# One factor of h's inverse block scale, multiplied by GpSimd in place of VectorE

**Profiler page.** How to read it: one execution, slowest core, us unless ns; L and a number is a source line. 1 busy time by engine, 2 the same in 40 slices (tenths; PEclk the granted TensorE clock), 3 DMA queues, 4 the chain that set the end, 5 groups by cost and what they waited for, 6 DMA issues and landing times.

```text
span 2379.7 us, 44220 instructions
## 1 busy us (share of the span) xinstructions
PE 2280.0 (96%) x13378; PEld 1887.0 (79%) x13378; DVE 1937.7 (81%) x3769; ACT 1418.7 (60%) x2948; POOL 1382.4 (58%) x1289
## 2 busy tenths in 40 slices
PE   0699999999999999999999999999999999999998
PEld 0588888888888888888888888888888888888886
DVE  7678888887888888788888888888788888878884
ACT  2556666656666656666656666656666665666662
POOL 5056565565655566655666655565655656665554
PEclk9899999999999999999999999999999999999999
DMA  3000110010110010111001011001011001011000
GB/s 101 16 17 28 35 34 26 17 34 28 34 35 27 18 32 28 35 34 35 17 25 35 28 35 34 26 17 35 29 34 35 25 17 35 28 35 34 25 16 10
DMA packets 63896, 70.91 MB, mean 30 GB/s; under 512 B 4844, under 2 KB 56816, under 8 KB 63600
## 3 DMA queue, kind: packets, MB, share of 16 engines
q1 hardware_dynamic: 61560, 66.80, 9.5%
q10 hardware_dynamic: 2040, 0.54, 0.1%
HBM read 37.97 MB, written 16.78 MB: 23 GB/s over the span
## 4 chain that ended last, share of the span: by engine, by line
PE 72%; DVE 8%; issue 8%; POOL 7%; ACT 4%; DMA 0%; SPq 0%; DVEq 0%; ACTq 0%; POOLq 0%
PE bank L651 16%; PE bank L641 13%; PE bank L759 12%; PE bank L768 8%; PE bank L737 4%; PE bank L749 3%; PE bank L724 2%; PE bank L732 2%; PE bank L707 2%; POOL hv L1195 2%; POOL hv L1190 2%; PE bank L628 1%; PE bank L764 1%; PE bank L697 1%; PE bank L689 1%
## 5 line engine op out<-in xcount | busy, mean ns | idle before, releaser
L759 PE MATMUL bank<-wdown_t,ht 128*128 128x256 f32 (+1 forms) x1536 | 384.7, 392 | 4.0 <-ACT ht L995 1.9
L1503 DVE SCALAR_TENSOR_TENSOR xcs<-xraw,cw,xcs 128x512 f32<-128x512 f32 x480 | 368.6, 806 | 3.8 <-ACT xcs L930 2.8
L1199 POOL TENSOR_TENSOR rg<-rq,minus_half 128x1 f32<-128x1 f32 x128 | 97.9, 765 | 443.3 <-DVE rq L1578 443.3
L759 PEld LDWEIGHTS bank<-wdown_t,ht 128*128 128x128 f32 (+1 forms) x1536 | 271.8, 190 | 81.2 <-issue 49.2
L651 PE MATMUL bank<-wgu_hi,xqt_hi 128*128 128x512 f32 (+1 forms) x768 | 299.5, 390 | 2.2 <-DVE less_sum L1488 1.2
L651 PE MATMUL bank<-wgu_lo,xqt_hi 128*128 128x512 f32 (+1 forms) x768 | 287.2, 374 | 0.0
L651 PE MATMUL bank<-wgu_hi,xqt_lo 128*128 128x512 f32 (+1 forms) x768 | 286.9, 374 | 0.0
L1190 POOL TENSOR_TENSOR hv<-hv,hrs 128x704 f32<-128x704 f32 x128 | 177.7, 1388 | 148.4 <-DVE hrs L1524 144.5
L641 PE MATMUL bank<-u2t_hi,win_hi 128*128 128x512 f32 x576 | 246.2, 427 | 14.2 <-ACT arena L957 7.7
L768 PE MATMUL bank<-wout_t,g 128*128 128x256 f32 x1024 | 252.6, 389 | 0.0
L977 ACT ACTIVATE he<-hv 128x704 bf16<-128x704 f32 x128 | 102.4, 800 | 243.6 <-POOL hv L1190 243.6
(11 more groups left out here) (192 smaller groups left out, 5706.1 us busy)
## 6 DMA issues: line engine op xcount, KB each, us to landing
u_norm<-in_L_attn_u SPq DMA_DIRECT2D x32, 512.0 KB, 3.6
u_in<-in_L_attn_u SPq DMA_DIRECT2D x32, 512.0 KB, 3.5
out<-u_in SPq DMA_DIRECT2D x32, 512.0 KB, 3.0
arena<-xcs SPq DMA_DIRECT2D x96, 128.0 KB, 2.4
arena<-in_L_attn_in_proj_w SPq DMA_DIRECT2D x1, 1152.0 KB
hv<-in_L_ffn_w_down SPq DMA_DIRECT2D x1, 704.0 KB, 9.7
arena<-in_L_ffn_w_gate SPq DMA_DIRECT2D x1, 640.0 KB, 8.4
arena<-in_L_ffn_w_up SPq DMA_DIRECT2D x1, 640.0 KB, 9.9
```

Of the source, the lines that this page charges most:

```text
L759: nc.tensor.matmul(banks[b][:, DIM:2 * DIM], ht[0:w, t % 2, k, :], wdown_t[0:w, k, :], start=(k == 0), stop=(k == FT - 1))
L1503: dve.scalar_tensor_tensor(out=xc[h][:, m, :], in0=xraw[:, m, j:j + BLOCK], scalar=cw[:, m, j:j + 1], in1=xc[h][:, m, :], op0=ALU.mult, op ...
```

**Starting point.**

- median of 3 executions: 2380.61 us
- profiled execution, its time: 2381.41 us
- profiled execution, its span: 2379.7 us
- mean granted clock of TensorE, as a share of full: 0.994
- the scaling on VectorE (L1524): 128 instructions, 185 to 1272 ns, median 188 ns
- first hv multiply on GpSimd (L1190): 177.7 us in 128, 1388 ns each
- second hv multiply on GpSimd (L1195): 195.7 us in 128, 1529 ns each

**Computes.**

```python
def fp4_quant_dequant(x):
    xb = x.reshape(shape[:-1] + (shape[-1] // BLOCK, BLOCK))     # BLOCK = 16
    scale = jnp.max(jnp.abs(xb), axis=-1, keepdims=True) / 6.0
    scale = jnp.maximum(scale, jnp.float32(1e-12))
    xn = xb / scale
    idx = jnp.searchsorted(_MID, jnp.abs(xn))
    q = _GRID[idx] * jnp.sign(xn) * scale
    return q.reshape(shape)
...
gate = fp4_linear(x, w_gate)
y = fp4_linear(x, w_up)
h = jax.nn.silu(gate) * y
return fp4_linear(h, w_down)
```

**Patch.** GpSimd waits for the reciprocal, multiplies the 44 inverse scales of each row by the factor itself, waits for that result, and then multiplies `hv`. VectorE no longer has that instruction nor the wait in front of it. The semaphore that counts the scaling is now raised, and its first credit given, by GpSimd.

```diff
         @blk.gpsimd
...
-            for s in (rstd1_done, rstd2_done, xv_done, xq_done, att_done, ce_done,
+            for s in (rstd1_done, rstd2_done, xv_done, xq_done, hscale_done, att_done, ce_done,
...
             def h_over_scale(at, t):
+                pool.wait_ge(*hrs_done.at(at, t))
+                pool.sem_inc(waited, 1)
+                pool.tensor_scalar(hrs[:, t % 2], hrs[:, t % 2], JUST_BELOW, None, ALU.mult).then_inc(hscale_done.sem, 1)
+                v = hv[:, t % 2].rearrange("p (b e) -> p b e", e=FP4)
                 pool.wait_ge(*hscale_done.at(at, t))
-                v = hv[:, t % 2].rearrange("p (b e) -> p b e", e=FP4)
                 pool.tensor_tensor(v, v, spread(hrs[:, t % 2], HB), ALU.mult).then_inc(hv_done.sem, 1)
...
@@ h_make
                 dve.reciprocal(hrs[:, t % 2], hs[:, t % 2]).then_inc(hrs_done.sem, 1)
-                dve.wait_ge(*hrs_done.at(at, t))
-                dve.tensor_scalar(hrs[:, t % 2], hrs[:, t % 2], JUST_BELOW, None, ALU.mult).then_inc(hscale_done.sem, 1)
```

More of the change, by code:

```diff
@@ L1287, in _ @@
                       xscale_done, xt_done, xround_done, dt_part_done, dtr_done, minus_abs_done, one_plus_done, lost_done, dt_rest_done, dt_done, da_done, sum_lo_done, less_sum_done, tap_done, u2t_done, xqt_done, h_done, hamax_done, hs_done, hrs_done,
-                      hscale_done, htm_done, hround_done, xdt_done, bw_done, rq_done, mix_done,
+                      htm_done, hround_done, xdt_done, bw_done, rq_done, mix_done,
                       out_done, yd_done, state_done):
```

**Estimate beforehand.** TensorE was taken to set the end, busy 2280.0 of 2379.7 us, with about 35 us of idleness to win from. GpSimd's added 38 us was expected to meet slack, giving no change: 2381 us, 8 times in 10 between 2375 and 2388.

**Outcome.** New time over old: 0.998, so close to no change.

The changed kernel took 2374.48 us (median of 12, 2371.60 to 2378.20) beside 2379.43 us (median of 12) for the kernel before: a ratio of 0.998 with a 95% interval of 0.9973 to 0.9988, so 5 us faster. The profiled execution took 2372.39 us with a span of 2370.3 us. The spans of the two profiled executions are 9.4 us apart, more than the medians: 3.4 us of that lie ahead of the second half's running sums (the matmuls of L675, one group in each half) and behind the last half's, where TensorE's granted clock fell to 0.5 for stretches that differ from one execution to the next.

What follows compares the result with a forecast made beforehand.

Steps and rivals of the forecast that it cites:

- "No change": Whole kernel: 2381 us, 8 times in 10 between 2375 and 2388; within 0.2% had chance 0.72.
- a gain from the freed VectorE time: TensorE's idleness: freed VectorE time removes some 5 us of 35, called less likely; faster by over 0.2% had chance 0.12.
- 35 us of TensorE idleness: TensorE over the whole run, start and drain included: about 35 us idle besides the 64.8 us setup wait, little to win.
- The 443.3 us that GpSimd waited for rq: GpSimd in front of its root: waits of 3.5 us at a time, where its longer queue is caught up.
- 0.19 us, the duration in one tile: VectorE's scaling: one 0.19 us instruction per tile taken away, 128 of them, 24 us of VectorE.
- GpSimd's price: GpSimd's added instruction on 44 columns: 0.2 us plus 0.1 us wait on its result, 0.3 us per tile, 38 us over the run.
- 0.38 forecast: Reciprocal's end to the big multiply: 0.30 us becomes 0.08 + 0.2 + 0.1, where GpSimd was waiting for the scale.
- forecast 0.3: The hv multiply where GpSimd was itself late: hv comes 0.3 us later.
- this delay meets slack: hv's delay of 0.1 or 0.3 us: absorbed at GpSimd's wait for rq and where VectorE idles for the rounding copy.
- The forecast's worst case: First hv multiply, 34 passes on the last-ending chain: each passes 0.3 us to TensorE, adding 10 us; slower by over 0.2% 0.16.

**Why the prediction was wrong.**

**The main cause.** In each half sequence TensorE waited 0.09 or 0.20 us, by turns, ahead of the down projection of tile 2 for ht, the transposed h that ScalarE copies out of PSUM. In ScalarE's fixed order the square of tile 2's gate stands ahead of that copy. The gate, GpSimd's product of the scan's output g with the activated z, came late, because in GpSimd's order it stands behind the root of tile 1, which waits for rq, the mean square that VectorE makes for it. With the scaling of tile 3 off VectorE, rq came 1.1 to 1.2 us earlier and the wait was gone. Counted in the traces, the waits (0.09 and 0.20 us) and 0.02 us at the first matmuls behind them make 15 x 0.11 + 15 x 0.22 = 5.0 us in 30 halves, and the measured gain is 5 us (by its interval 2.9 to 6.4), from 2379.43 to 2374.48 us. With only the last of the four tiles scaled by GpSimd the kernel took 2375.3 us and the wait was gone too. With the gate held up by 2.4 us of spare multiplies on GpSimd, and VectorE's program as changed, TensorE waited 53.5 us for ht and the kernel took 2453.4 us.

**"No change" was forecast, 2381 us, in a range of 2375 to 2388; 2374.48 us was measured.** The step that failed is the one that called a gain from the freed VectorE time less likely, "some 5 us". That gain came, and had that size; the size had been a guess out of 35 us of TensorE idleness, so its agreement is luck. I had followed only hv to TensorE, where the waits were 1.6 us before and after, and had read the freed VectorE time as time of an engine that is not the bottleneck. What I did not follow was VectorE's own order behind the scaling, over da (the step sizes times the decay rates) and the convolution's taps to rq, and from rq over GpSimd and ScalarE to TensorE. The 443.3 us that GpSimd waited for rq, which I took for slack, was the sign of that path: whatever ends such a wait sets the time of what stands behind it. It fell to 360.6 us. Of the 6.5 us between 2381 and 2374.48, 1.2 are the base: the kernel before had a median of 2380.61 us in three executions and 2379.43 in twelve.

**The size of what VectorE loses was wrong.** I took 0.19 us, the duration in one tile, for all 128 scalings, 24 us. The group's row has 58.6 us, 458 ns on average, since the scaling of tile 2 took 1.27 us beside GpSimd's multiply for att. VectorE's busy time fell by 83.8 us in all, more than its own instruction, as da (44.8 us before, 9.1 after) and a product with the norm's first root (43.2 and 5.2) got out from beside GpSimd's big multiply, the first one on hv; two others came to lie beside it (the normalizing passes 44.2 to 77.5 us, a scaling of the first rounding's inverse scales 6.2 to 35.5).

**GpSimd's price was somewhat too low.** 0.2 us were estimated for its instruction and 0.1 us for the wait on its result; 0.33 and 0.08 us were measured. From the end of the reciprocal to the big multiply it was 0.60 us in three tiles of four, in place of 0.30 before and 0.38 forecast, as GpSimd's instruction started 0.19 us behind the reciprocal and not 0.08. In tile 2, where GpSimd was late itself, the multiply came 0.42 us later (forecast 0.3).

**That this delay meets slack was right.** TensorE's waits at the transposes of hv stayed at 2.2 us. The forecast's worst case, 2391 us with each delay passed on to TensorE, did not happen: in the changed kernel even one spare multiply of 0.73 us on GpSimd in front of the gate brought no stall back.

**How much of it is collision.** VectorE's da pass took 1.3 to 1.4 us beside GpSimd's big multiply and ended with it; where it started ahead of that multiply it took 0.2 us. The Trainium skill, "SBUF — State Buffer", section "SBUF: two separate sides", says that a VectorE instruction with two SBUF inputs and a GpSimd instruction that reads SBUF exclude each other for a whole instruction, whichever starts first; by that rule da waits out the multiply, and the trace agrees (1.39 us against 0.19). But the gain in time does not need da's escape: with the factor left out on both engines da still lay beside the multiply, rq came only 0.17 to 0.25 us earlier, and the kernel took 2375.5 us, 0.998 of before. With VectorE scaling into a spare tile beside GpSimd's new instruction, only da's escape was left, and the kernel took 2374.6 us. Each was enough, because there were only 0.09 and 0.20 us per half to win. Of the 1.1 to 1.2 us by which rq came forward, 0.9 to 1.1 buy nothing more.

**What stays open.** With GpSimd scaling tiles 0 to 2 and VectorE tile 3 the kernel took 2375.5 us, a ratio of 0.9988 (0.9979 to 0.9997), while its stall was nearly that of before. 1.2 us are explained by the halves in which rq came 0.08 us earlier. In its trace the stretch from the second half's sums to the last's is 2.4 us shorter than before, as against 5.95 us in the changed kernel; the other 1.2 us lie within the scatter: apart from the stall, that stretch was from 1.2 us longer to 1.4 us shorter than before in the kernels without it. With one spare multiply ahead of the gate the ratio was 0.9993 (0.9983 to 1.0003), though its trace shows no stall and is 6.4 us shorter over that stretch.

**What to carry to other kernels.**

An instruction taken off an engine that is not the bottleneck is worth what it shortens on the path that ends at the bottleneck's next small wait, so follow that engine's order behind the instruction to what others wait for, not only the buffer that the instruction writes. The bottleneck's waits need not stand in a list of waits: here the list had 1.9 us for ht, in two waits, and the 5 us in 30 halves showed only in the steps from one instruction's start to the next's (0.31 us from the last matmul of the sums to the first of the down projection, in place of 0.11). Take an instruction's duration from its whole group, since in one tile it may be 0.19 us and in the next 1.27.

**What the runs showed of the hardware that was not expected.**

- The collision of VectorE and GpSimd shows on both engines. GpSimd's root took 1.00 us beside VectorE's tap and 0.58 us where the tap was over; two of VectorE's taps took 3.56 us beside GpSimd's multiplies and 1.40 us otherwise. With a step of 0.15 us on VectorE (rq of tile 1) put ahead of two passes of 0.9 us, such neighbours made VectorE late for a bank of PSUM: TensorE waited 53.1 us for it, and the kernel took 2456.8 us, 77.6 more than before, with a mean granted clock of 0.985 in place of 0.994.
- A stall of TensorE can cost more than its length. With the gate held up by three multiplies, the wait of 1.67 us for ht was followed by the lower clock in eleven halves, every other one up to 1640 us of the 2451; the waits of the halves between them, and of those after, were not. Busy time by stretch in one such half (us, busy per engine, then the granted clock):

```profile
890.00:904.00 14.00, 13.90 (x90) 11.29 (x90) 12.59 (x26) 6.25 (x10) 9.10 (x10) 1.00 0.07 17
904.00:908.00 4.00, 2.43 (x9) 2.08 (x10) 3.94 (x6) 3.13 (x7) 1.76 (x2) 0.87 0.21 46
908.00:912.00 4.00, 4.00 (x11) 2.43 (x10) 2.25 (x5) 0.52 (x1) 1.16 (x2) 0.50 0.00 0
```

The clock was at 2.4 GHz (1.00) up to 904 us, fell in the stretch that holds the wait (0.87 on average), and was at 1.2 GHz (0.50) behind it; the twelve matmuls of that down projection took 4.47 us where they take 3.05 in the halves without the lower clock. Of the 79 us by which this kernel is slower than the changed one, 51 are waits for ht (53.5 us against 2.2). The mean granted clock was 0.986 in a span of 2451.2 us as against 0.995 in 2370.3; counted at full speed the clock withheld 34 and 12 us, so by this estimate some 22 us more are the clock's.
